# A 27-feature interaction tower: repeated features in the spare slots, four chunks of pairs instead of five, grams between layers

### Which function is being tuned?

```python
e = jnp.stack([tbl_0[ids[:, 0]], ..., tbl_25[ids[:, 25]]], axis=1)        # 512 x 26 x 128
combined = jnp.concatenate([dense[:, None, :], e], axis=1)               # 27 features
interactions = jnp.einsum('bfd,bgd->bfg', combined, combined)
z = interactions[:, iu, ju]                                              # 351 pairs, i < j
h = jnp.concatenate([z, dense], axis=1)                                  # 512 x 479
h = jnp.maximum(h @ W_top1 + b_top1, 0.0)                                # 479 x 512
h = jnp.maximum(h @ W_top2 + b_top2, 0.0)                                # 512 x 256
y = h @ W_top3                                                           # 256 x 1
```

### What does the change do?

Three things are changed.

- The features are put in another order in `feat` (four gathered ones, the dense one, the twelve of the lookups, the other ten gathered), and the first five are repeated in slots 27 to 31. With them each block in PSUM has 32 rows, and all pairs fit in four chunks of 128 rows instead of five. The memsets of the spare slots and of `pairs` go; in their place are copies of the dense feature and of the first four gathered ones, for tiles 0 and 1 in one copy each, for tiles 2 and 3 as a second copy out of PSUM.
- Gram 1 runs between the two halves of layer 1 of tile 0, gram 2 between those of tile 1, gram 3 ahead of the last chunk of layer 1 of tile 2. The turns and the copies on both engines are placed to suit. In the last tile the chunks of layer 1 are done one by one, the first ahead of layer 3 of the tile before.
- The matmuls that do nothing but keep TensorE busy at the start are 2 and 3 instead of 2 and 8.

```diff
...
 PARTS = 2
-FEATURE_AT = [0] + [f + 1 for f in MATMUL_TABLES] + [f + 1 for f in GATHER_TABLES]
-FIRST_GATHERED = 1 + LOOKUPS
 GROUP = 4
+DENSE_SLOT = GROUP
+LOOKUP_SLOT = DENSE_SLOT + 1
+GATHER_SLOT = [n if n < GROUP else LOOKUP_SLOT + LOOKUPS + n - GROUP for n in range(GATHERS)]
+AGAIN = FEATURES
+FEATURE_AT = ([f + 1 for f in GATHER_TABLES[:GROUP]] + [0] + [f + 1 for f in MATMUL_TABLES]
+              + [f + 1 for f in GATHER_TABLES[GROUP:]])
 TURNS = [(0, 0, 4), (0, 4, 8), (0, 8, 12), (0, 12, 14), (1, 0, 4), (1, 4, 8), (1, 8, 12), (1, 12, 14), (2, 0, 4), (2, 4, 8), (2, 8, 12), (2, 12, 14), (3, 0, 4), (3, 4, 8), (3, 8, 12), (3, 12, 14)]
 TURNS_UP_TO = [sum(1 for turn in TURNS if turn[0] <= t) for t in range(TILES)]
-TURNED_BEHIND = [[], [], [0], [1], [], [2], [3], [], [4], [5], [], []]
-WARM_UPS = [2, 8]
-WARM_WAIT = 12
+TURNED_BEHIND = [[], [], [0], [1], [], [2], [3], [], [4], [], [], [5]]
+WARM_UPS = [2, 3]
...
 BLOCK = 2
-NINE = FEATURES // 3
-SLOTS = -(-NINE // 2)
-UNDER = [0, 0, 2, 2]
-OVER = [1, 1, 0, 0]
-OVER_LANES = [2 * NINE, 2 * NINE, NINE, NINE]
-COLUMNS = [len(range(g % 2, NINE, 2)) for g in range(QUAD)]
+SLOTS = 4
+UNDER = [(19, 2, 1), (4, 2, 1), (23, 2, 1), (8, 2, 1)]
+OVER = [(3, 4, 2), (15, 2, 1), (0, 11, 2), (6, 6, 2)]
+OVER_LANES = [12, 19, 12, 15]
...
-        last_hid1_ps = [hid_ps[0][:, 0, :], hid_ps[1][:, 0, :], turn_ps[0][:, 0, :], turn_ps[1][:, 0, :]]
+        last_hid1_ps = [turn_ps[0][:, 0, :], turn_ps[1][:, 0, :], hid_ps[0][:, 0, :], hid_ps[1][:, 0, :]]
...
         ident_set = sem("ident_set")
-        rest_set = sem("rest_set")
+        again_set = sem("again_set")
...
-        pad_set = sem("pad_set")
...
                 if t == 0:
                     pe.wait_ge(lookup_out, LOOKUPS)
                     pe.wait_ge(dense_out, 1)
-                    pe.wait_ge(rest_set, 1)
-                elif t == 2:
+                if t <= 1:
+                    pe.wait_ge(again_set, t + 1)
+                if t == 2:
                     pe.wait_ge(rest_out, LOOKUPS - WHOLE)
                 if t >= 1:
                     pe.wait_ge(pairs_out_v, t)
...
                                             start=(k == 0), stop=(k == CHUNKS2 - 1))
                 last.then_inc(y_done, 1)
-            def layers(t, turn_inside, turn_behind):
-                for c in range(CHUNKS1):
-                    layer1(t, c)
-                    if c == 2:
-                        turn(turn_inside)
-                for k in range(CHUNKS1):
-                    layer2(t, k)
-                turn(turn_behind)
-                layer3(t)
+            def last_layer1(t, c):
+                if c == 2:
+                    pe.wait_ge(hid2_out, CHUNKS2 * t)
+                elif c == 3:
+                    pe.wait_ge(y_out, t)
+                layer1_dense(t, c, last_hid1_ps[c])
+                if c == 0:
+                    pe.wait_ge(pairs_out_v, t + 1)
+                    pe.wait_ge(pairs_out_s, 2 * t + 2)
+                layer1_pairs(t, c, last_hid1_ps[c])
             def last_layers(t):
-                pe.wait_ge(y_out, t)
-                for c in range(CHUNKS1):
-                    layer1_dense(t, c, last_hid1_ps[c])
-                pe.wait_ge(pairs_out_v, t + 1)
-                pe.wait_ge(pairs_out_s, 2 * t + 2)
-                for c in range(CHUNKS1):
-                    layer1_pairs(t, c, last_hid1_ps[c])
                 for k in range(CHUNKS1):
                     pe.wait_ge(hid1_out, t * CHUNKS1 + (k + 1))
                     for c in range(CHUNKS2):
...
                     turn(k)
             look_up(LOOKUPS - 2)
             look_up(LOOKUPS - 1)
+            for k in TURNED_BEHIND[LOOKUPS - 1]:
+                turn(k)
             gram(0)
+            look_up_rest(LOOKUPS - 2)
             turn(6)
-            look_up_rest(LOOKUPS - 2)
+            look_up_rest(LOOKUPS - 1)
             turn(7)
-            look_up_rest(LOOKUPS - 1)
-            turn(8)
-            gram(1)
             for s in range(SLOTS + 1):
                 pe.wait_ge(w1_in[s], 16)
             pe.wait_ge(w2_in, 16)
             pe.wait_ge(small_in, 64)
-            layers(0, 9, 10)
+            layer1(0, 0)
+            turn(8)
+            layer1(0, 1)
+            gram(1)
+            layer1(0, 2)
+            turn(9)
+            layer1(0, 3)
+            for k in range(CHUNKS1):
+                layer2(0, k)
+            turn(10)
+            layer3(0)
+            layer1(1, 0)
+            layer1(1, 1)
             turn(11)
             gram(2)
-            layers(1, 12, 13)
+            layer1(1, 2)
+            turn(12)
+            layer1(1, 3)
+            for k in range(CHUNKS1):
+                layer2(1, k)
+            turn(13)
+            layer3(1)
             layer1(2, 0)
             layer1(2, 1)
             turn(14)
+            layer1(2, 2)
             turn(15)
             gram(3)
-            layer1(2, 2)
             layer1(2, 3)
             for k in range(CHUNKS1):
                 layer2(2, k)
+            last_layer1(3, 0)
             layer3(2)
+            last_layer1(3, 1)
+            last_layer1(3, 2)
+            last_layer1(3, 3)
             last_layers(3)
         def ids_of(n):
             return ids_sb[n % RING][:, :] if n < SPREAD else ids_sb[n % RING].bitcast(i32)[:, :]
-        def bring_out_turned(copy, k):
+        def bring_out_turned(copy, k, at=None):
             t, first, end = TURNS[k]
-            slots = feat[:, bass.ts(t, P // BLOCK), FIRST_GATHERED + first:FIRST_GATHERED + end, :]
+            at = GATHER_SLOT[first] if at is None else at
+            slots = feat[:, bass.ts(t, P // BLOCK), at:at + end - first, :]
             return copy(slots.rearrange("p a f b -> p f a b"),
                         turn_ps[k % 2][:, 0:end - first, :].rearrange("p f (a b) -> p f a b", b=BLOCK))
-        def bring_out_columns(copy, t, q, g, lanes, block):
-            first = NINE * block + g % 2
-            at = FEATURES * (q % BESIDE)
-            source = gram_ps[LANE * q:LANE * q + lanes, :, at + first:at + NINE * (block + 1):2]
-            to = pairs[t % 2][LANE * g:LANE * g + lanes, 0:COLUMNS[g], LANE * q:LANE * (q + 1)]
-            return copy(to, source.rearrange("p n f -> p f n"))
+        def bring_out_columns(copy, t, q, g, lanes, columns):
+            first, a, b = columns
+            first += FEATURES * (q % BESIDE)
+            source = gram_ps[LANE * q:LANE * q + lanes, :, first:first + 2 * a]
+            source = source.rearrange("p n (i j) -> p n i j", j=a)[:, :, :, 0:b + 1:b]
+            to = pairs[t % 2][LANE * g:LANE * g + lanes, :, LANE * q:LANE * (q + 1)]
+            return copy(to.rearrange("p (i j) n -> p i j n", j=2), source.rearrange("p n i j -> p i j n"))
         def bring_out_under(copy, t, q):
             for g in range(QUAD):
-                last = bring_out_columns(copy, t, q, g, FEATURES, UNDER[g])
+                last = bring_out_columns(copy, t, q, g, LANE, UNDER[g])
             return last
         def bring_out_over(copy, t, q):
...
                         turned_out(k)
                 if n == 6:
                     dve.wait_ge(dense_in, 16)
-                    nc.vector.tensor_copy(feat[:, :, 0, :], dense_rows[:, :].rearrange("p (m j) -> p m j", j=BLOCK)).then_inc(dense_out, 1)
-            nc.vector.memset(feat[:, :, FEATURES:LANE, :], 0.0).then_inc(rest_set, 1)
-            for n in range(2):
-                nc.vector.memset(pairs[n][:, :, :], 0.0).then_inc(pad_set, 1)
+                    nc.vector.tensor_copy(feat[:, :, DENSE_SLOT, :], dense_rows[:, :].rearrange("p (m j) -> p m j", j=BLOCK)).then_inc(dense_out, 1)
+            nc.vector.tensor_copy(feat[:, :, AGAIN + DENSE_SLOT, :], dense_rows[:, :].rearrange("p (m j) -> p m j", j=BLOCK))
+            for t in range(2):
+                dve.wait_ge(turn_out_v, 2 * t + 1)
+                tile = feat[:, bass.ts(t, P // BLOCK), :, :]
+                nc.vector.tensor_copy(tile[:, :, AGAIN:AGAIN + GROUP, :], tile[:, :, 0:GROUP, :]).then_inc(again_set, 1)
             def pairs_out(t):
                 dve.wait_ge(gram_done, t + 1)
-                if t == 0:
-                    dve.wait_ge(pad_set, 2)
                 if t >= 2:
                     dve.wait_ge(hid1_done, CHUNKS1 * (t - 1))
                 for q in (0, 1):
...
                     last = bring_out_over(nc.vector.tensor_copy, t, q)
                 last.then_inc(pairs_out_v, 1)
+            def first_turned_out(k):
+                dve.wait_ge(turn_done, k + 1)
+                bring_out_turned(nc.vector.tensor_copy, k)
+                bring_out_turned(nc.vector.tensor_copy, k, AGAIN).then_inc(turn_out_v, 1)
+            pairs_out(0)
             turned_out(6)
-            pairs_out(0)
-            turned_out(8)
+            first_turned_out(8)
             pairs_out(1)
             turned_out(10)
             pairs_out(2)
-            turned_out(12)
+            first_turned_out(12)
```

(46 more changed lines are left out.)

### Where does the old version spend its time?

One profiled execution on the slowest core, in us unless ns is written; L12 is line 12 of the kernel. 1 busy time (PEld: TensorE's weight loads), 2 busy tenths in 40 slices (PEclk: granted clock), 3 DMA queues, 4 the chain that ended last, 5 costly groups with the idle time before them and its releaser, 6 DMA issues.

```text
span 118.8 us, 2752 instructions
## 1 busy us (share of the span) xinstructions
PE 107.6 (91%) x1086; PEld 95.1 (80%) x1086; DVE 74.2 (62%) x171; ACT 75.5 (63%) x172; POOL 68.2 (57%) x63
## 2 busy tenths in 40 slices
PE   4999999999999999966995999879999989976992
PEld 3798888888888888746994999849999779964990
DVE  2798999999999999986099069020791020780000
ACT  5599989799999897950286068540783430783222
POOL 2787778878877788787776777777730000000000
DMA  1969999976776993471121211212210000000000
GB/s 34 267 204 372 362 381 315 333 243 244 263 242 170 332 337 104 116 221 44 50 66 44 63 52 50 65 46 52 63 44 0 0 0 6 6 3 0 0 0 1
DMA packets 8578, 15.44 MB, mean 130 GB/s; under 512 B 2163, under 2 KB 2163, under 8 KB 8566
## 3 DMA queue, kind: packets, MB, share of 16 engines
q1 hardware_dynamic: 6774, 11.60, 28.7%
q0 software_dynamic: 1792, 3.67, 11.3%
HBM read 15.27 MB, written 0.00 MB: 128 GB/s over the span
## 4 chain that ended last, share of the span: by engine, by line
PE 48%; DVE 37%; ACT 7%; issue 6%; POOL 0%; POOLq 0%; DVEq 0%
DVE onehot L470 22%; PE gram_ps L290 14%; PE hid_ps L302 11%; DVE parts L473 6%; PE hid_ps L373 4%; DVE pairs L431 4%; ACT pairs L431 4%; PE gram_ps L250 4%; PE hid_ps L324 3%; PE hid_ps L297 3%; DVE feat L423 2%; PE turn_ps L302 2%; DVE feat L481 2%; ACT hid L583 2%; PE turn_ps L271 2%
## 5 line engine op out<-in xcount | busy, mean ns | idle before, releaser
L223 POOL DMA_INDIRECT rows<-tbl,index x56 | 67.5, 1205 | 18.4 <-issue 16.8
L250 PE MATMUL gram_ps<-onehot,parts 128*128 128x512 f32 (+1 forms) x192 | 44.0, 382 | 0.7 <-ACT onehot L558 0.6
L250 PEld LDWEIGHTS gram_ps<-onehot,parts 128*128 128x128 f32 x192 | 34.4, 191 | 7.7 <-ACT onehot L558 0.8
L470 DVE TENSOR_SCALAR onehot<-ids_sb,row_id 128x512 fp32r<-128x512 int32 (+1 forms) x77 | 31.6, 477 | 0.7 <-PE gram_ps L250 0.6
L431 ACT COPY pairs<-gram_ps 27x160 f32<-27x160 f32 (+2 forms) x64 | 17.4, 272 | 19.3 <-PE gram_ps L290 18.4
L431 DVE COPY pairs<-gram_ps 27x160 f32<-27x160 f32 (+2 forms) x64 | 19.2, 300 | 13.9 <-PE gram_ps L290 12.9
L290 PE MATMUL gram_ps<-feat 128*64 128x54 f32 x512 | 16.2, 222 | 4.0 <-DVE feat L481 1.5
L290 PEld LDWEIGHTS gram_ps<-feat 128*64 128x64 f32 x512 | 15.8, 138 | 4.9 <-issue 4.1
L302 PE MATMUL hid_ps<-pairs,w_sb 128*128 128x128 f32 x140 | 17.8, 275 | 0.0
L302 PEld LDWEIGHTS hid_ps<-pairs,w_sb 128*128 128x128 f32 x140 | 16.7, 192 | 0.0
L423 DVE COPY feat<-turn_ps 128x512 f32<-128x512 f32 x8 | 5.5, 689 | 14.5 <-PE turn_ps L271 14.4
(11 more groups left out here) (43 smaller groups left out, 54.8 us busy)
## 6 DMA issues: line engine op xcount, KB each, us to landing
table_sb<-padded SPq DMA_DIRECT2D x24, 256.0 KB, 5.3
ids_sb<-ids_rows SPq DMA_DIRECT2D x10, 256.0 KB, 4.9
w_sb<-w SPq DMA_DIRECT2D x6, 256.0 KB, 6.2
rows<-tbl,index POOLq DMA_INDIRECT x56, 5.8
w_sb<-w SPq DMA_DIRECT2D x1, 512.0 KB, 3.8
dense_rows<-dense_t SPq DMA_DIRECT2D x1, 256.0 KB, 6.7
dense_sb<-dense_pair_columns SPq DMA_DIRECT2D x1, 256.0 KB, 5.9
index<-ids SPq DMA_DIRECT2D x1, 52.0 KB, 1.8
```

Source lines behind the costliest of these rows:

```text
L223: pool.indirect_dma_start(rows[:, t, n, :], None, tables[f], bass.IndirectOffsetOnAxis(ap=index[:, t, f:f + 1], axis=0),).then_inc(gathere ...
L250: last = nc.tensor.matmul(lookup_bank(n), parts[n % 2][:, part, c * DIM:(c + 1) * DIM], onehot[n % 2][:, c, 0:samples(n)].rearrange("p (a ...
L470: nc.vector.tensor_scalar(onehot[n % 2][:, c, :], ids_of(n), row_id[:, c:c + 1], None, ALU.is_equal).then_inc(onehot_set_v, 1)
```

### How fast was the old version?

| what | before |
|---|---|
| median of three runs (lowest, highest) | 121.61 us (121.12, 121.99) |
| the profiled execution, its own time | 121.0 us |
| its span in the trace | 118.8 us |
| granted clock of TensorE | 1.00 |
| TensorE matmul, busy | 107.6 us (91%) |
| VectorE, busy | 74.2 us (62%) |
| ScalarE, busy | 75.5 us (63%) |
| GpSimd, busy | 68.2 us (57%) |

### Did it help?

New time over old: 0.9422, so faster.

| what | after |
|---|---|
| median of four runs (lowest, highest) | 116.17 us (114.69, 117.89) |
| the kernel before, beside it, median of four | 121.80 us (121.12, 122.79) |
| ratio after to before, 95% interval | 0.9422 (0.9307 to 0.9538) |
| the profiled execution, its own time; its span | 114.99 us; 113.2 us |
| granted clock of TensorE | 1.00 |

The medians are over all four executions, the ratio over the undisturbed ones alone, so it is a little smaller than the quotient of the medians. In the ratio the change takes off 5.8%, which is 7.0 us; the medians differ by 5.6 us. The four executions of the changed kernel took 114.69, 114.99, 117.35 and 117.89 us, so the median lies in a gap between two and two; the profile is of the one at 114.99 us.

The account below looks back on a forecast made before the run. Lookups, with VectorE, ScalarE and TensorE close together, bind up to the first gram; behind it TensorE, stopped by pair copies and queued activations. 0.3 + 1.1 + 3.6 + 1.5 = 6.5 us off 121.6 gives 115.1 us, range 113.4 to 117.3.

Parts of the forecast that it names:

- Layer 1: Pair matmuls of layer 1: one chunk fewer saves 0.22 us, times 16, so 3.6 us, nearly all on the path.
- Gram 0 ahead: Start of gram 0: shorter repeating copies replace the 2.20 us memset, so it starts about 1.1 us earlier.
- Warming matmuls: Kernel start: ten passes go ahead of the first lookup, which then waits for its one-hot columns; 0.3 us gained.
- Order: Behind gram 0: layer 1 of tiles 0 and 1 fills grams' waiting time; 1.5 us gained net of waits.
- The way to the other side: First two lookups: fewer warming matmuls leave TensorE at half pace, adding some 7 us, 122.1 us; chance of slower 0.02.

### Why was the prediction right, and which terms were off?

The change took the kernel from 121.80 to 116.17 us (ratio 0.942, interval 0.931 to 0.954). The forecast was 115.1 us with a range of 113.4 to 117.3: the time lies in it, 1.1 us above its middle. That distance is not a measure of the steps: two of the four executions took 114.69 and 114.99 us and two 117.35 and 117.89 us, and run again six times the kernel had a median of 115.30 us. The main cause is the packing of the pairs in four chunks: sixteen times layer 1 runs four pair matmuls instead of five, and putting a fifth back alone costs 3.3 us from the first gram to the end.

- **Layer 1, forecast 3.6 us for 16 chunks at 0.22 us.** Mechanism right, size close. A chunk's pair matmuls went from 1.12 to 0.89 us. With a fifth matmul put back the stretch from gram 0 to the end grew from 60.0 to 63.3 us. That is 15 chunks; the sixteenth, the last of tile 2, runs while VectorE and ScalarE copy the products of gram 3 and would be hidden at either length. This step counted it as gain.
- **Gram 0 ahead, forecast 1.1 us.** Mechanism right: the 2.20 us memset that released gram 0 went off the path; copies of 0.45 and twice 0.41 us came in its place and ended 1.2 us before gram 0, which is now released by a turn. With the eight warming matmuls of before and no memset gram 0 began at 53.52 instead of 54.46 us, so the term is 0.94 us. With the memset put back in front of the copies TensorE was idle 1.40 us instead of 0.19 us before gram 0 and the time rose to 116.81 us.
- **Warming matmuls, forecast 0.3 us.** The prediction took ten passes out, let the first lookup wait for its one-hot columns, and counted 0.3 us as left. The wait came (0.80 us), but VectorE's third table of columns began 0.65 us earlier; that only 0.35 us arrived at gram 0 has another reason, so the size is right by luck. With eight of them put back, gram 0 began only 0.35 us later and the time was 115.20 us, not to be told from the kernel after (115.30 us when run again). What was missed is where the rest went: TensorE waited 0.9 us at 42 us for the gathered rows of turn 4, the first of tile 1. In the profile with the fifth matmul, where the program is the same up to gram 0 and this wait absent, gram 0 began at 52.86 us instead of the 53.52 us with eight warming matmuls, which is the whole 0.65 us. The prediction held that the gathers land just in time; behind gram 0 TensorE never waited for one, here it did. The last gather of this turn was issued 2.8 us later than in the kernel before (35.95 against 33.18 us) and took 6.6 instead of 4.4 us to land, though the code of the gathers is unchanged.
- **Together, up to gram 0,** 1.3 us were measured (54.46 to 53.17) where 1.4 were forecast.
- **Order, forecast 1.5 us net of waits.** With the old order put back alone, the stretch from gram 0 to the end was 61.2 against 60.0 us, so the order gives 1.2 us. The term had been made as a remainder between the sum of the others and a walk through the new order. The walk had gram 3 at 94.1 us and the end 3.2 us closer behind it; gram 3 came at 94.48 us and the end 2.7 us closer (21.4 to 18.7 us). The forecast waits of about 1 us in tiles 0 and 1, where the second layer's activation stands behind copies on ScalarE, are there: TensorE waited 1.03 and 1.04 us ahead of layer 3 in the profile of the changed kernel.
- **The way to the other side, 122.1 us if TensorE stayed at half pace without warming, did not come.** The granted clock is 1.00, the upper of its two levels, in every stretch of either profile and tells nothing apart here. The pace does. The half pace was there at the start of the first lookup: its first six passes of 512 columns took 0.40 us each on average, where later ones take 0.24 us. It ended within that lookup and not after two, and the time stood ahead of a wait of 0.80 us for ScalarE's columns. From 8.43 us on the lookups ran at 0.24 us a pass. The kernel with eight warming matmuls begins in the same way: the first sixteen passes take 0.27 us each on average.

The sum of what was measured in the profiles is 1.3 us up to gram 0 and 4.3 us behind it (3.1 for the packing in the old order, 1.2 for the order), 5.6 us of span, against 6.5 forecast. The shortfall is 0.3 us in the order, 0.1 us at the start, and 0.5 us in the packing. The packing's part is a balance. Chunks did not all pay in full: under the old order ScalarE works without a gap from 68.7 us on, mostly at copies of pairs, and releases layer 2 of tile 0 at 74.6 us, and between grams 1 and 3 ten shorter chunks saved 1.5 and not 2.2 us. The shorter copies gave some back: 0.26 us between grams 0 and 1, where no chunk runs. Under the new order more of the chunks pay, so the two do not add up exactly when taken one at a time (3.3 + 1.2 = 4.5 us, against 4.3). The time of the profiled execution fell by 6.0 us, 0.4 us more than its span; no term of the prediction stands for that, and it brings the time nearer to the forecast than the terms do.

How long gathers take is told by the profile of the changed kernel: 2.5 us from issue to landing between 60 and 92 us, and 5.7 us in the median between 5 and 50 us, when 256 KB table loads run beside them.

```profile
q1 hardware_dynamic: 6000, 10.13, 69.5%
...
rows<-tbl,index POOLq DMA_INDIRECT x25, 5.7
```

Those are the DMA queues and issues between 5 and 50 us: the table loads' queue takes 69.5% of the sixteen engines, and a gather needs more than twice its time in the quiet stretch. Between 43.5 and 47.9 us that queue takes only 9.2%, VectorE is as busy as before (all of the time), and the median to landing is 3.2 us, so most of the difference goes with the table loads. The length of the issue itself does not: GpSimd needs 1.93 us for one at 45.70 us, in that stretch, and 0.94 to 0.95 us for each from 53 us on, when VectorE has finished the columns of the lookups. That points to VectorE's work as what stretches the issues and moved the gathers of turn 4; no run separates it. The Trainium skill, page "DMA: Bandwidth & Descriptors", section "Anatomy of one DMA — SWDGE (gpsimd) path", gives about 2.0 us plus the bytes over 436 GB/s for one transfer issued by GpSimd; for 64 KB (128 rows of 512 bytes) that is an estimate of 2.15 us by that page. The trace comes near it in the quiet stretch (2.5 us) and is far from it in the loaded one (5.7 us), and there the measurement decides.

### What carries over to other kernels?

When matmuls are taken out of a nearly full engine, count them one by one along the chain: here 15 of 16 paid in full in the new order, and the sixteenth had been hidden already; in the old order those of tiles 0 and 1 paid only in part. When a start becomes faster, do not take the landing times of the old trace as fixed: here a gather whose code was unchanged landed 5.0 us later (37.6 to 42.57 us), and this, more than the 0.9 us that TensorE was ahead, made it late. And a memset of padding that stands before the first consumer is best replaced by useful copies that are short and end before the last real producer: here 1.2 us before it.

### What did the runs show that was not expected?

Of the waits of TensorE for a gather during the lookups, the early one was given back and the late ones were not: 0.92 us at turn 2 (23.02 us) left gram 0 at 52.87 us, while 0.9 to 1.3 us at turn 4 (42.6 to 43.7 us) came with gram 0 at 53.17 to 54.27 us. Kernels whose programs are the same up to gram 0 thus begin it up to 1.4 us apart (52.86 to 54.27 us), by when the rows of turn 4 land. The executions of the changed kernel also lie up to 3.2 us apart (114.69 to 117.89 us) and those with the fifth matmul 2.2 us, while those with the order, the memset or the warming matmuls put back stay within 0.5 us each; moving turn 4 did not close that, and why is open.
